# A fused attention and expert kernel on one core: an own drain order per engine, three routing groups, another order of the first two batches

## The edit

The drain is taken out of the pipeline: each engine has a list of calls of its own. Routing goes in groups of 10, 4 and 2 tiles, and TensorE adds the regions' bases and the counts of earlier tiles, in place of VectorE's scan. GpSimd scatters four tiles ahead of its last attention product and six behind it. At the start the shared expert's weight is set first, the weights of the chosen two are computed behind the second product, the row biases are made in batch 0 with a scratch operand in PSUM, and TensorE has 14 warm-up products, not 12. Loads, helper names and some tiles (to PSUM) move as well. The core of the diff:

```diff
-ROUTES = ((0, TT - 4), (TT - 4, TT))
+ROUTES = ((0, 10), (10, 14), (14, TT))
...
-WARM_UP = 12
+WARM_UP = 14
...
-        s_max = x0[:, 3 * D:3 * D + 2 * NH].rearrange("p (t h) -> p t h", t=2)
+        route_bank = gu_bank[1][:, 0, :]
+        l_exp = route_bank[:, 0:TT * E].rearrange("p (t e) -> p t e", e=E)
+        l_max, l_first = (route_bank[:, TT * E + i * TT:TT * E + (i + 1) * TT] for i in (0, 1))
+        max_at = (x0[:, 3 * D:3 * D + 2 * NH], gu_bank[0][:, 0, 0:2 * NH])
+        s_max = [max_at[b >= B - 2].rearrange("p (t h) -> p t h", t=2) for b in range(B)]
...
         def pipeline(step):
-            for n in range(B + 4):
+            for n in range(B):
...
             pipeline(step)
-            for r in range(len(ROUTES)):
-                scatter(r)
+            prod1(7)
+            values(6, 1)
+            values(6, 0)
+            scatter(0, 0, 4)
+            values(7, 0)
+            scatter(0, 4, 10)
+            scatter(1, 10, 14)
+            scatter(2, 14, TT)
...
+            take_y(7)
+            take_rows(4)
+            take_q1(7)
+            route_exp(0)
+            take_kv0(7)
+            exponential(6)
+            take_mixed(5)
+            take_rows(5)
+            exponential(7)
+            copy_prob()
+            take_mixed(6)
+            take_rows(6)
             route_exp(1)
+            take_mixed(7)
+            take_rows(7)
+            route_exp(2)
...
+            def count_cols(a, b):
+                return y_bank[:, a * E:b * E].rearrange("p (t e) -> p t e", e=E)
+
+            def count_tile(j, a, b):
+
+                pe.matmul(count_cols(a, b), ones_b[:], onehot[:, j, :].unsqueeze(1).broadcast_to([128, b - a, E]),
+                          start=False, stop=False, skip_group_check=True)
+
             def route_count(r):
 
                 a, b = ROUTES[r]
+                end = b + (r == len(ROUTES) - 1)
                 pe.wait_ge(s["y_read"], B)
+                pe.wait_ge(parts_ready, 1)
+                wait(pe, rr_slot, r)
+                pe.matmul(count_cols(a, end), ones_b[:], region_b[:].unsqueeze(1).broadcast_to([128, end - a, E]),
+                          start=True, stop=False, skip_group_check=True)
+                for j in range(a):
+                    count_tile(j, a, end)
                 pe.wait_ge(rr_onehot, r + 1)
-                pe.matmul(y_bank[:, a * E:b * E], earlier_b[:], onehot_b[:, a * E:b * E], start=True, stop=True)
-                pe.matmul(y_bank[:, (TT + a) * E:(TT + b) * E], ones_b[:], onehot_b[:, a * E:b * E],
-                          start=True, stop=True).then_inc(count_mm, 1)
+                for j in range(a, end - 1):
+                    count_tile(j, j + 1, end)
+                pe.matmul(count_cols(a, b), earlier_b[:], onehot[:, a:b, :], start=False, stop=True, skip_group_check=True)\
+                    .then_inc(count_mm, 1)
...
+            down_proj(7, 4)
+            down_proj(7, 5)
+            token_rows(4)
+            qkv1_mm(7)
+            qkv0_mm(7)
+            route_count(0)
+            mixed_turn(5)
+            out_proj(5)
+            token_rows(5)
+            mixed_turn(6)
+            out_proj(6)
+            token_rows(6)
+            mixed_turn(7)
+            out_proj(7)
             route_count(1)
+            token_rows(7)
+            route_count(2)
...
+            nc.vector.memset(weight[:, :, TOP_K:TOP_K + 1], 1.0).then_inc(weight_one, 1)
...
                 dve.wait_ge(bias_step, 6 + i)
                 if i == 0:
-                    dve.wait_ge(fold_mm, 3)
-                bias_part(i, x2[0:3, 2 * D:2 * D + TW], bias_spare[:], 3 * D)
+                    dve.wait_ge(fold_read, 2)
+                bias_part(i, x2[0:3, 2 * D:2 * D + TW], x0[0:3, 0:TW], 3 * D)
...
             def route_slots(r):
 
                 a, b = ROUTES[r]
-                n = b - a
+                dve.wait_ge(rr_onehot, r + 1)
                 dve.wait_ge(count_mm, r + 1)
-                link(nc.vector.tensor_copy(total[:, a:b, :],
-                                           y_bank[:, (TT + a) * E:(TT + b) * E].rearrange("p (t e) -> p t e", e=E)))
-
-                src, k, shift = total, 0, 1
-                while shift < n:
-                    dst = scan[k % 2]
-                    nc.vector.tensor_copy(dst[:, a:a + shift, :], src[:, a:a + shift, :])
-                    link(nc.vector.tensor_tensor(dst[:, a + shift:b, :], src[:, a + shift:b, :], src[:, a:b - shift, :], ALU.add))
-                    src, k, shift = dst, k + 1, 2 * shift
-                nc.vector.tensor_tensor(taken[:, r + 1, :], taken[:, r, :], src[:, b - 1, :], ALU.add).then_inc(rr_taken_f, 1)
-                link(nc.vector.tensor_tensor(place[:, a:b, :], src[:, a:b, :], total[:, a:b, :], ALU.subtract))
                 link(nc.vector.tensor_tensor(place[:, a:b, :], y_bank[:, a * E:b * E].rearrange("p (t e) -> p t e", e=E),
-                                             place[:, a:b, :], ALU.add))
-                link(nc.vector.tensor_tensor(place[:, a:b, :], place[:, a:b, :],
-                                             taken[:, r, :].unsqueeze(1).broadcast_to([128, n, E]), ALU.add))
-                link(nc.vector.tensor_tensor(place[:, a:b, :], place[:, a:b, :], onehot[:, a:b, :], ALU.mult))
+                                             onehot[:, a:b, :], ALU.mult))
                 link(nc.vector.reduce_sum(slot_f[:, a:b], place[:, a:b, :], AX))
                 nc.vector.tensor_copy(slot[:, a:b], slot_f[:, a:b]).then_inc(rr_slot, 1)
...
+                    subtract(n - 2)
+                unit(n, 1)
+                if n == 0:
+                    top_weights()
...
+                    rows_bias(0)
+                    rows_bias(1)
+                    rows_bias(2)
+                    rows_bias(3)
+                    rows_bias(4)
+                    rows_bias(5)
+                    rows_bias(6)
...
+            make_x1(4)
+            scores(6, 1)
+            values_sum(5, 1)
+            maximum(6)
+            route_sub(0)
+            subtract(6)
+            normalise(5)
+            values_sum(5, 0)
+            route_onehot(0)
+            mix_tokens(5)
+            scores(7, 1)
+            prod0(7)
+            route_slots(0)
+            scores(7, 0)
+            route_prob(0)
+            maximum(7)
+            subtract(7)
+            make_x1(5)
+            values_sum(6, 1)
+            values_sum(6, 0)
+            normalise(6)
+            mix_tokens(6)
+            values1_last()
+            make_x1(6)
+            values_sum(7, 1)
+            values_sum(7, 0)
             route_sub(1)
+            normalise(7)
+            mix_tokens(7)
             route_onehot(1)
-            dve.wait_ge(rr_taken_f, 2)
+            route_prob(1)
+            make_x1(7)
             route_slots(1)
-
-            dve.wait_ge(rr_taken_f, 3)
-            final = taken[:, len(ROUTES), :]
+            route_sub(2)
+            route_onehot(2)
+            route_prob(2)
+            route_slots(2)
+
+            final = y_bank[:, TT * E:(TT + 1) * E]
```

More of the change, by code:

```diff
@@ L42 @@
           ("cond_rows", B), ("wout", D), ("bout", 1), ("wbase", D), ("base", D), ("lora_a", D), ("lora_b", D),
-          ("earlier_row", D), ("falling", E), ("region", E), ("ramp", E * TT), ("up_to", E * E), ("slot_tile", OWNED)]
+          ("earlier_row", D), ("falling", E), ("region_part", E), ("ramp", E * TT), ("up_to", E * E), ("slot_tile", OWNED)]
 AT, CONST_W = {}, 0
@@ L131, in adaln_program @@
         rows = sb("rows", [128, TT, ROW])
-        l_max = sb("l_max", [128, TT])
-        l_exp = sb("l_exp", [128, TT, E])
         l_sum = sb("l_sum", [128, TT])
         l_eq = sb("l_eq", [128, TT, E])
-        l_first = sb("l_first", [128, TT])
-        onehot = sb("onehot", [128, TT, E])
-        onehot_b = sb("onehot_b", [128, TT * E], BF16)
+        onehot = sb("onehot", [128, TT, E], BF16)
         earlier_b = sb("earlier_b", [128, 128], BF16)
+        region_b = sb("region_b", [128, E], BF16)
         ones_b = sb("ones_b", [128, 128], BF16)
-        total = sb("total", [128, TT, E])
-        scan = [sb(f"scan{i}", [128, TT, E]) for i in (0, 1)]
         over = sb("over", [128, E, TT])
@@ L184, in adaln_program @@
         empty_out = sem("empty_out")
-        rt, r_expd, top_done, chosen_done, weight_done = (
-            sem(n) for n in ("rt", "r_expd", "top_done", "chosen_done", "weight_done"))
+        rt, r_expd, top_done, chosen_done, weight_one, weight_done = (
+            sem(n) for n in ("rt", "r_expd", "top_done", "chosen_done", "weight_one", "weight_done"))
         x_hi_done, x_lo_done = sem("x_hi_done"), sem("x_lo_done")
@@ L203, in adaln_program @@
         s = {n: sem(n) for n in names.split()}
-        rr, rr_sub, rr_exp, rr_onehot, count_mm, rr_slot, rr_taken_f, rr_taken, rr_owner, rr_cols = (
-            sem(n) for n in ("rr", "rr_sub", "rr_exp", "rr_onehot", "count_mm", "rr_slot", "rr_taken_f",
```

(172 more changed lines are left out.)

38 lines of the change are left out of this document (11 added, 27 removed).

## The computation

```python
# x: 8 x 256 x 128 (2048 tokens); cond_8: 8 x 8 router logits, one row per batch
def cond(x, logits):                     # per batch: the top 2 of 8 gated experts, and a shared one
    w, sel = top_k(softmax(logits), 2); w = w / w.sum()
    return sum_k(w[k] * mlp(x, expert[sel[k]])) + mlp(x, shared)
    # mlp: (gelu(x @ gate) * (x @ up)) @ down, 128 -> 512 -> 128
def attn(x):                             # 16 heads of 8; the heads of one token attend to each other
    q = x @ Wq + bq; k, v = split((x @ Wdown + bdown) @ Wup + bup)
    att = softmax(einsum('bthd,btgd->bthg', q, k) / sqrt(8))
    return einsum('bthg,btgd->bthd', att, v) @ Wout + bout
def cond2(x, w):                         # a base matrix and 8 LoRA experts weighted by cond_8
    return x @ W_base.T + b_base + 2 * lora(x, w)
def ffn(t):                              # per token: one of 8 experts
    p = softmax(t @ switch_w + switch_b); e = argmax(p)
    return (gelu(t @ w1[e] + b1[e]) @ w2[e] + b2[e]) * max(p)
x = x + attn(cond(x, cond_8))
out = x + ffn(cond2(x, cond_8))
```

## The kernel as it stood

| what | before |
|---|---|
| time, median of 3 runs | 285.68 us (283.02 to 288.48) |
| the profiled execution | 284.38 us, span 282.5 us |
| TensorE busy | 212.2 us (75%) |
| VectorE busy | 210.4 us (74%) |
| GpSimd busy | 193.9 us (69%) |
| ScalarE busy | 117.2 us (41%) |

### Its profile

One profiled execution on the slowest core, in us unless ns is written; L12 is line 12 of the kernel. 1 busy time (PEld: TensorE's weight loads), 2 busy tenths in 40 slices (PEclk: granted clock), 3 DMA queues, 4 the chain that ended last, 5 costly groups with the idle time before them and its releaser, 6 DMA issues. The chain is left out here.

```text
span 282.5 us, 4650 instructions
## 1 busy us (share of the span) xinstructions
PE 212.2 (75%) x1337; PEld 177.3 (63%) x1338; DVE 210.4 (74%) x361; ACT 117.2 (41%) x240; POOL 193.9 (69%) x110
## 2 busy tenths in 40 slices
PE   7699929999899999999999633325100489899960
PEld 3678827888797888978888312112000489899950
DVE  3966694879999999999999999696640246565640
ACT  4735303656737549365393412000100165555630
POOL 1323534699999999999999898501775017676762
PEclk9999977999999999999999955555555599999996
DMA  5975500332303303233000690000292322233300
GB/s 182 294 253 184 184 0 2 114 111 74 130 23 111 111 20 124 82 114 113 1 2 0 249 418 3 0 0 1 106 259 98 100 58 76 80 82 96 88 24 0
DMA packets 14389, 28.04 MB, mean 99 GB/s; under 512 B 2319, under 2 KB 8209, under 8 KB 14368
## 3 DMA queue, kind: packets, MB, share of 16 engines
q1 hardware_dynamic: 11872, 23.61, 25.4%
q0 software_dynamic: 1504, 3.23, 3.5%
q10 hardware_dynamic: 992, 0.94, 1.1%
HBM read 23.32 MB, written 4.91 MB: 100 GB/s over the span
## 5 line engine op out<-in xcount | busy, mean ns | idle before, releaser
L606 PE MATMUL gu_bank<-xt_hi,gu_hi 128*128 128x256 f32 x192 | 62.5, 325 | 6.7 <-DVE hid L873 5.7
L607 PE MATMUL gu_bank<-xt_lo,gu_hi 128*128 128x256 f32 x192 | 54.3, 283 | 0.0
L608 PE MATMUL gu_bank<-xt_hi,gu_lo 128*128 128x256 f32 x192 | 54.2, 282 | 0.0
L464 ACT ACTIVATE gelu<-gu_bank 128x512 f32<-128x512 f32 x48 | 28.7, 598 | 52.4 <-PE gu_bank L608 52.1
L621 PE MATMUL y_bank<-hid,down 128*128 128x256 f32 x192 | 46.7, 380 | 1.8 <-DVE hid L873 1.8
L873 DVE SCALAR_TENSOR_TENSOR hid<-gu_bank,weight,gelu 128x512 f32<-128x512 f32 x48 | 35.1, 742 | 12.5 <-ACT gelu L464 7.9
L606 PEld LDWEIGHTS gu_bank<-xt_hi,gu_hi 128*128 128x128 f32 x192 | 36.8, 192 | 10.6 <-DVE hid L873 5.6
L363 POOL TENSOR_TENSOR gu_lo<-gu,gu_hi 128x1024 fp32r<-128x1024 f32 x14 | 33.3, 2381 | 9.3 <-ACT gu_hi L458 9.3
L387 POOL TENSOR_TENSOR pv_prod<-prob,kv 128x2048 f32<-128x2048 f32 x8 | 36.4, 4552 | 4.2 <-DVE mixed L1028 4.2
L621 PEld LDWEIGHTS y_bank<-hid,down 128*128 128x128 f32 x192 | 34.6, 189 | 7.3 <-DVE hid L873 2.0
L377 POOL TENSOR_TENSOR qk_prod<-qkv 128x2048 f32<-128x2048 f32 x8 | 36.6, 4570 | 3.0 <-ACT qkv L497 3.0
(11 more groups left out here) (166 smaller groups left out, 365.4 us busy)
## 6 DMA issues: line engine op xcount, KB each, us to landing
gu<-in_experts SPq DMA_DIRECT2D x14, 512.0 KB, 3.6
fw<-in_ffn SPq DMA_DIRECT2D x8, 578.0 KB, 7.3
down<-in_experts SPq DMA_DIRECT2D x17, 256.0 KB, 3.8
pv_prod<-slot_dram SPq DMA_DIRECT2D x23, 133.0 KB, 2.1
gu<-in_experts SPq DMA_DIRECT2D x5, 256.0 KB, 3.5
xt<-in_x_t SPq DMA_DIRECT2D x1, 896.0 KB, 7.5
slot_dram<-empty SPq DMA_DIRECT2D x5, 133.0 KB, 3.4
slot_dram<-empty ACTq DMA_DIRECT2D x4, 133.0 KB, 3.7
```

What stands on the lines that cost most here:

```text
L464: nc.scalar.activation(gelu[:, n % 2, :], g_bank[n % 2], ACT.Gelu_apprx_tanh).then_inc(gelu_done, 1)
L606: pe.matmul(o, gu_hi[i][:, a:a + 128], xt_hi[:, cols], start=True, stop=False)
L607: pe.matmul(o, gu_hi[i][:, a:a + 128], xt_lo[:, cols], start=False, stop=False)
L608: last = pe.matmul(o, gu_lo[i][:, a:a + 128], xt_hi[:, cols], start=False, stop=True)
```

## On the chip

| what | before | after |
|---|---|---|
| time, median of 4 runs | 286.51 us (283.02 to 288.48) | 270.2 us (267.86 to 271.09) |
| span of the profiled execution | 282.5 us | 269.2 us |
| last hidden product of the expert batches ends | 154.85 us | 146.47 us |
| first transpose of the token experts starts | 221.56 us | 205.09 us |
| drain between the two | 66.7 us | 58.6 us |

What follows compares the result with a forecast made beforehand. The prediction took two stretches, the start and the drain, to bound the time where the change acts. 285.7 - 8 (start) - 7 (drain) = 270.7 us; it predicted 270.5 us, range 264 to 277.

Steps and rivals of the forecast that it cites:

- 8 us off at the start: Start of the kernel: idle TensorE, slow clock and earlier first product, less what may be given back, counted as 8 us.
- 7 in the drain: Drain: ten scatters start some 20 us earlier, so token experts start near 214 us instead of 221.6; 7 us.
- the forecast's own sum: Whole kernel: 285.7 - 8 - 7 = 270.7 us, beside the stated prediction of 270.5 us.
- 4.4 of idle TensorE: Start: the three-row addition falls from 4.70 to some 0.3 us, returning about 4.4 us of idle TensorE.
- 1.7 of slow clock: Start: TensorE's clock, at 0.72 and 0.71 for 12 us, returns up to 1.7 us (6 x 0.29).
- The rest of the start: Start: first hidden product no longer waits for expert weights (until 10.44 us); with first batch's order, 1 to 3 us.
- given back later: From 60 us on all three busy engines are full, so some of the start's gain may be lost; 8 us counted.
- The next limit: End of drain: region-end fills, issued from 204.36 to 208.2 us, 3.4 us to land; experts start near 214 us.
- The feared way to slower: Another two-SBUF vector operation meets GpSimd, reordered waits delay last attention batches 10 us, gains lost: 292 us; slower 0.02.

## Review

### Why the prediction was right

The time was forecast at 270.5 us and measured at 270.2: 16.3 us less than the 286.51 of the kernel before. The forecast took 8 us off at the start and 7 in the drain; the traces show 8.4 and 8.1. Both causes that it named were shown by changing each alone. That the time fits to 0.3 us is in part luck: single runs lie up to 5.5 us apart before and 3.2 after, both gains were somewhat larger than forecast, the kernel before came out 0.8 us slower than the 285.7 it was reckoned from, and the forecast's own sum gave 270.7. Point by point:

- **The main cause at the start: one small vector operation stood behind a GpSimd product.** The forecast said that an addition on three rows, with both tensors in SBUF, cost 4.70 us while GpSimd ran, and that its scratch operand in PSUM would return about 6 us (4.4 of idle TensorE, 1.7 of slow clock). With that one operand moved and all else as before, the addition took 0.35 us beside the same product, TensorE's clock stayed full, the expert batches ended 5.8 us earlier, and the kernel took 278.98 us, 0.978 of before. With the old start put back under the new drain the addition took 4.70 us again, and the batches ended at 154.77 us (154.85 before). In the trace of before, GpSimd's product ran from 33.54 to 38.07 us, and the addition from 33.52 to 38.22:

```profile
33.54 4.53 POOL L377 TENSOR_TENSOR qk_prod<-qkv 128x2048 f32<-128x2048 f32 x1 [2.97 <-ACT qkv L497]
```

This is a wait to the product's end. The Trainium skill's page "SBUF — State Buffer", section "Who interferes with whom", says that a VectorE instruction with two SBUF inputs contends with a GpSimd instruction that reads SBUF, and that the one that comes second is blocked until the first is done. The trace agrees in the wait, 4.70 us against 0.35; which of the two came second it does not show, since their starts lie 0.02 us apart.
- **What the changed kernel does not tell.** There the addition also stands a batch earlier, at 25.21 us, where GpSimd has no instruction (24.25 to 27.02 us). The move alone, with the scratch left in SBUF, might have ended the wait as well; no run tried it.
- **What the stall cost behind itself.** The forecast priced it from two windows of six us: TensorE busy for 0.81 us in the first, its mean clock near 0.72 in both. TensorE's gap was 5.19 us before and 0.91 with the operand moved, 4.3 us less (4.4 forecast). The clock, full until 38 us, stood at half behind the gap:

```profile
39.00:45.00 6.00, 3.48 (x13) 3.06 (x14) 5.31 (x4) 0.52 (x2) 0.00 (x0) 0.50 0.00 0
```

(Stretch, length, busy us of TensorE, its weight loads, VectorE, ScalarE and GpSimd, clock, DMA.) With the operand moved, the fourth hidden product (VectorE's product of gelu, up and weight) of batch 1 started 4.0 us earlier (36.71 against 40.73 us) and the sixth 5.9 (42.28 against 48.16). The 1.9 us between them answer to the slow clock, forecast at up to 1.7.
- **The rest of the start.** The forecast gave 1 to 3 us for the first product that no longer waits for the expert weights and for the new order of batch 0; 2.6 us remained beside the operand (149.02 - 146.47). Of these, 1.45 were there at the third hidden product of batch 1 (32.48 against 31.03 us), and the other 1.1 came by the fourth (36.71 against 34.14). Which edits brought them was not separated.
- **No part of the start was given back later.** The forecast feared this, since three engines are full from 60 us on. But the lead was 8.4 us at the third hidden product of batch 2 (49.55 against 57.96 us), and the expert batches still end 8.4 us sooner, against 8 forecast.
- **The main cause in the drain: ten scatters while the last batches' attention still runs.** Before, 16 scatters of 1.26 us ran in a row from 196.64 to 216.9 us. Now four run ahead of GpSimd's last product and six behind it; the first is issued 23.1 us behind the last hidden product, not 41.8, and the drain is 8.1 us shorter (forecast 7). They can run then because the slots of the first group are known 19.5 us behind the last hidden product, where they were 40.8 before. With the first ten held back until 14 tiles were routed, and the new routing and vector order kept, the drain was 67.7 us, no shorter than before (66.7), and the kernel took 278.05 us. So the sums on TensorE and the shorter chain on VectorE, 1.5 us shorter from the last hidden product to the final counts (47.3 us against 48.8), bring nothing unless the scatters move. The final counts (tokens per expert, which set the fills of the region ends) before and after:

```profile
203.47 0.16 DVE L1131 CAST taken_u<-taken 128x8 uint32<-128x8 f32 x1
...
193.59 0.16 DVE L1193 CAST taken_u<-y_bank 128x8 uint32<-128x8 f32 x1
```

- **The next limit.** The forecast stopped the gain at the fill of the region ends and put the start of the token experts near 214 us by the old start, which is 205.6 with 8.4 us off; it was 205.09. Two sizes behind this were off and nearly cancel: the chain to the final counts, taken as unchanged, was 1.5 us shorter, and from there to the first transpose it took 11.3 us, where 214 implies 10.4. (By its own times, 221.6 and 214, the drain's gain was 7.6 us, put down as 7.) The chain of waits runs through the fill, 3.78 us from issue to landing, into the first row load. With all eight fills on one queue the drain was 2.2 us longer; the time of the whole kernel did not show it (269.14 us).
- **What the forecast did not have: the last stage's length.** It was taken as fixed and was 64.1 us in the profiled execution after, 60.9 before. Its first tiles run at half clock until the clock rises, and the moment differs from execution to execution, as told below. So the 13.3 us between the two profiled spans are less than the 16.5 of start and drain; the medians, 16.3 us apart, do not show that loss.
- **The feared way to slower did appear, in small.** The forecast feared that another vector operation with both tensors in SBUF meets GpSimd, and that reordered waits hold attention up by 10 us. A cast of ten numbers per partition in the new routing (f32 to integer, SBUF to SBUF) took 2.68 us beside a GpSimd product. The records, from VectorE's timeline after, VectorE's before (the cast of twelve numbers) and GpSimd's after:

```profile
163.28 2.68 DVE L1029 CAST slot<-slot_f 128x10 uint32<-128x10 f32 x1
...
188.66 0.17 DVE L1029 CAST slot<-slot_f 128x4 uint32<-128x4 f32 x1
```

```profile
195.52 0.17 DVE L985 CAST slot<-slot_f 128x12 uint32<-128x12 f32 x1
```

```profile
161.46 4.46 POOL L384 TENSOR_TENSOR pv_prod<-prob,kv 128x2048 f32<-128x2048 f32 x1
```

The first cast starts 1.82 us into the product and ends with it (165.96 and 165.92 us). In three other kernels with the new drain it took 2.67 to 2.69 us and ended 0.03 us behind the product each time. With GpSimd in no product a cast of four numbers took 0.17 us, and one of twelve 0.17 us in the kernel before. The chain of waits shows 2.56 us without work there. What it costs in the end was not tried. The other half of that fear did not come: VectorE's last sum over attention products (`mixed<-pv_prod`) ends 37.0 us behind the last hidden product, before and after.

### What to carry to other kernels

Look for a tiny vector operation whose duration is many times that of its neighbours of the same shape, and set its end beside GpSimd's: where both end together, try one operand in PSUM first: here that alone was worth 5.8 of the start's 8.4 us. Work that an engine must do one piece at a time (16 scatters of 1.26 us) belongs in the stretches where that engine waits for others, as soon as each piece's input is known. Compare kernels by stretches and not by totals alone, where one stretch varies by more than the effect.

### What the runs showed of the hardware

TensorE's clock rises at different times behind the same restart. All six profiled executions begin the token experts at half clock (1.2 GHz) after a drain with little matmul work, with the same first tiles. In microsecond windows from the first transpose, the clock left 0.50 in the 4th, 5th or 6th microsecond in three of them (the kernel with one fill queue, the kernel before, the new drain with the old start put back), and the last stage took 59.3, 60.9 and 59.9 us; it left 0.50 in the 10th or 11th in the other three, and the stage took 62.9, 64.1 and 63.1 us. The changed kernel and the one with all fills on one queue, whose last stage is the same program, fell on different sides; in the latter the second tile followed 0.98 us behind the first, not 1.49. Closer still are the changed kernel and the kernel before: in the first five windows TensorE's busy time and count of matmuls are the same (0.45, 0.51, 1.00, 1.00 and 1.00 us), and yet the clock rose in the 5th before and in the 11th after. Windows of the changed kernel (stretch, length, busy us of TensorE, its weight loads, VectorE, ScalarE and GpSimd, clock, DMA):

```profile
211.10:213.10 2.00, 1.66 (x8) 1.67 (x9) 0.00 (x0) 1.22 (x5) 0.00 (x0) 0.50 0.48 126
213.10:215.10 2.00, 2.00 (x11) 2.00 (x11) 1.24 (x4) 0.00 (x0) 0.46 (x1) 0.50 0.00 0
215.10:217.10 2.00, 2.00 (x18) 2.00 (x18) 0.76 (x4) 1.14 (x4) 0.00 (x0) 0.90 0.00 0
```

Windows of the kernel with one fill queue:

```profile
209.70:211.70 2.00, 2.00 (x13) 2.00 (x13) 0.79 (x2) 0.70 (x1) 0.00 (x0) 0.60 0.52 136
211.70:213.70 2.00, 0.57 (x6) 0.39 (x5) 0.50 (x1) 1.99 (x7) 0.00 (x0) 1.00 0.40 86
```

At half clock TensorE gets through 11 matmuls in two full microseconds, at 0.90 through 18. Part of the spread between runs of one kernel may come from this: of the four runs of the changed kernel, those with a mean clock of 0.888 and 0.887 took 269.33 and 267.86 us, those with 0.881 and 0.875 took 271.07 and 271.09. What decides the moment stays open, since no run varied it on purpose.

A cast of ten numbers per partition, with a single SBUF input, waits for GpSimd as the two-input addition does: 2.67 to 2.69 us in the four runs where it stood beside a product, against 0.17 for twelve numbers without. The section "Who interferes with whom" of the Trainium skill's page "SBUF — State Buffer" names casts among the operations that can take the port pair which VectorE shares with GpSimd; the trace agrees in that the cast, begun 1.82 us into the product, lasted to its end.
